# A decoder block on one core: the order of the first stage

## The chip, the cores and the metric

The kernel runs on one NeuronCore of a Trainium2 chip, as one program. The metric is the time of one execution on the device in microseconds (us); the median of three runs of the kernel before is 739.22 us (739.21 to 740.53). Everything is computed in float32. TensorE multiplies in its fp32r format, so each float32 operand is split into a high part (a rounded copy) and a low part (the operand minus the high part), and a product is three matmuls: high by high, high by low, low by high.

## The reference

One pre-norm decoder layer over 8 batches of 128 tokens with 512 features:

```
attn = einsum('ds,td->st', w1, w2) * sparse_mask          # 512 x 512, from weights alone
x = x + gelu(einsum('bds,st->bdt', layernorm(x), attn) + b2)
x = x + cross_attention(layernorm(x), ctx, mask, wq, wk, wv, wo)   # 32 query heads, 8 key/value heads, rope
x = x + ffn(layernorm(x))                                 # gate, up and down with low-rank terms
```

In the first line after the weight product, `b` is the batch, `d` and `s` are features: each batch's 128 normalised tokens are multiplied by the masked 512 x 512 weight product. Queries come from the normalised `x`, keys and values from the context `ctx`.

## The kernel before, in words

The program is written engine by engine (sync queue SP, TensorE = PE, ScalarE = ACT, VectorE = DVE, GpSimd = POOL), with semaphores between them. Nothing schedules it: the order on each engine is the order in which the code is written, and each engine takes its instructions strictly in that order.

There are three stages. The first, up to about 81 us, is the one that the change touches. It does the following.

- Weights and context come in 256 KB chunks through a ring of four staging buffers (`stg`), loaded by SP. ACT writes the high part of each chunk (`chunk`), and DVE (chunks 0 to 7, semaphore `wlo`) or POOL (from chunk 8, semaphore `chunk_lo`) the low part; only then may the buffer be loaded again. Chunks 0 to 7 are w1 and w2, 8 to 15 the context (`cT_h`, `cT_l`), 16 the keys' weights of the first group, 17 to 20 the queries', 21 and 22 the values', 23 to 26 the output weights.
- The weight product: four steps of k with four column blocks of three matmuls each, into four PSUM banks. DVE multiplies each bank by the sparse mask `spm` (tile `atf`), ACT makes `at_h`, DVE makes `at_l` by a subtraction of two tiles that both lie in SBUF.
- For each batch b: DVE computes mean and variance (`norm_stats(0, b)`, three instructions), POOL the inverse root (`rstd`), DVE the normalised `xn` (`norm_a(1, b)`), PE transposes it in four blocks (`transpose_a(1, b)`), ACT and DVE split the transposed tile (`split_a`), PE multiplies it by `at_h` and `at_l` (12 matmuls and one for the bias), ACT applies gelu, POOL adds the result to `xres`, and the second norm goes the same way, written (2, b), into `xT` again.
- Projections: `project(t)` is 12 matmuls for one tile t of 512 tokens. The first seven tiles are done in the first stage: keys and four query heads of tokens 0 to 511 (the first half), then keys and the first query head of the second half. DVE rotates each (`rope`, three instructions), POOL adds the two halves of the rotation (`add_rope`).

The loop `for b in range(B + LAG)` with B = 8 and LAG = 3 carries all of this on every engine, so that the second norm of batch b - 3 goes beside the first product of batch b. `early_tiles` says after which step b PE does which projections, `early_chunks` which chunks ACT and POOL split in step b. The second stage is the attention, 64 slots of one key/value head and one batch, from 80.9 us on; the first slot waits until the needed projections are rotated (`rope_add`). The third is the feed-forward part.

## Time and profile before

| | |
|---|---|
| median of 3 runs | 739.22 us (739.21 to 740.53) |
| the profiled execution, its own time | 739.78 us |
| its span in the trace | 737.7 us |
| busy in the span: PE / DVE / ACT / POOL | 704.4 / 515.2 / 302.6 / 359.0 us |
| mean granted TensorE clock | 0.993 |
| first slot of the attention begins | 80.94 us |

The span runs from the first to the last instruction in the trace; 2.1 us of the execution lie outside it. In the rows below, a time in brackets behind "idle before" is how long the engine had nothing in hand just ahead of the row, and the arrow names what it waited for. PE rows last longer than the distance to the next row, since matmuls are pipelined; the distance between starts is what one costs.

### The profile page before, as it was taken

How to read it: one execution, taken by the hardware profiler on the slowest of the kernel's cores; microseconds unless marked ns; L12 is line 12 of the kernel's file. 1: busy time of each engine (PE TensorE's matmuls, PEld its weight loads, DVE VectorE, ACT ScalarE, POOL GpSimd, SP SyncE). 2: the span in 40 equal slices, each digit the busy share in tenths (PEclk: the TensorE clock that was granted, in tenths of full speed). 3: DMA queues.
4: the chain of work that ended last, by engine and by line, in shares of the span. 5: the costliest groups of instructions: out<-in, count | busy, mean ns of one | idle time of the engine just before them, and what ended most of it. 6: DMA issues, size and time to landing. Idle time of an engine off the chain costs nothing. (4 is left out here: it accounts for less than half of the span.)

```text
span 737.7 us, 11793 instructions
## 1 busy us (share of the span) xinstructions
PE 704.4 (95%) x3624; PEld 584.0 (79%) x3624; DVE 515.2 (70%) x1304; ACT 302.6 (41%) x903; POOL 359.0 (49%) x299
## 2 busy tenths in 40 slices
PE   6799999999999999999999999999999999978895
PEld 5567888888888888888888888888888878755664
DVE  5867666666765766666656666676666668999976
ACT  4552344253434334335343434334333347634331
POOL 1688534354744433545524444455343424566552
PEclk9999999999999999999999999999999999999998
DMA  8532101111111000102110010121110042000011
GB/s 301 167 86 87 44 30 29 30 43 29 52 51 43 28 29 15 57 28 57 43 30 28 28 43 28 29 71 43 30 29 1 1 136 60 1 0 1 0 58 57
DMA packets 19630, 35.50 MB, mean 48 GB/s; under 512 B 2635, under 2 KB 3659, under 8 KB 19587
## 3 DMA queue, kind: packets, MB, share of 16 engines
q1 hardware_dynamic: 19587, 35.01, 15.8%
q8 instruction: 17, 0.28, 0.2%
q14 instruction: 26, 0.21, 0.1%
HBM read 32.91 MB, written 2.10 MB: 47 GB/s over the span
## 5 line engine op out<-in xcount | busy, mean ns | idle before, releaser
L1240 POOL TENSOR_TENSOR pr<-pr,rc 128x512 f32<-128x512 f32 x64 | 66.6, 1041 | 294.3 <-DVE rc L1054 294.3
L725 ACT CAST pT_h<-ps 128x512 fp32r<-128x512 f32 x64 | 37.6, 587 | 242.2 <-PE ps L511 242.2
L995 DVE TENSOR_TENSOR pT_l<-ps,pT_h 128x512 fp32r<-128x512 f32 x64 | 44.2, 691 | 101.6 <-ACT pT_h L725 101.6
L261 PE MATMUL ps<-wo_h,o_h 128*128 128x512 f32 x256 | 105.9, 414 | 2.6 <-DVE o_l L1018 2.3
L1211 POOL TENSOR_TENSOR qr<-qr,rot 128x512 f32<-128x512 f32 x80 | 102.5, 1288 | 9.9 <-DVE rot L944 9.8
L763 ACT ACTIVATE pr<-pr,nmx 128x128 f32<-128x128 f32 x256 | 99.7, 393 | 12.7 <-DVE nmx L1035 12.7
L261 PE MATMUL ps<-xT_h,wq_h 128*128 128x512 f32 x256 | 104.1, 407 | 0.8 <-DVE rot L944 0.7
L263 PE MATMUL ps<-wo_h,o_l 128*128 128x512 f32 x256 | 100.8, 394 | 0.0
L263 PE MATMUL ps<-xT_h,wq_l 128*128 128x512 f32 x256 | 100.2, 391 | 0.0
L262 PE MATMUL ps<-wo_l,o_h 128*128 128x512 f32 x256 | 100.2, 391 | 0.0
L262 PE MATMUL ps<-xT_l,wq_h 128*128 128x512 f32 x256 | 99.7, 389 | 0.0
L500 PEld LDWEIGHTS ps<-qr 128*128 128x128 f32 x512 | 66.9, 191 | 5.2
L500 PE MATMUL ps<-qr 128*128 128x128 f32 x512 | 67.4, 274 | 0.0
L941 DVE TENSOR_TENSOR qr<-ps,cst 128x512 f32<-128x512 f32 x80 | 55.2, 690 | 14.4 <-PE ps L263 13.5
L1035 DVE CUSTOM_DVE_ANT_0 pr<-ps,maskq 128x128 f32<-128x128 f32 x256 | 58.5, 284 | 3.2 <-issue 3.2
L261 PEld LDWEIGHTS ps<-wo_h,o_h 128*128 128x128 f32 x256 | 48.2, 188 | 12.5 <-DVE o_l L1018 3.9
L263 PEld LDWEIGHTS ps<-wo_h,o_l 128*128 128x128 f32 x256 | 48.0, 188 | 10.9
L263 PEld LDWEIGHTS ps<-xT_h,wq_l 128*128 128x128 f32 x256 | 48.0, 188 | 10.4
L261 PEld LDWEIGHTS ps<-xT_h,wq_h 128*128 128x128 f32 x256 | 48.3, 189 | 10.0 <-issue 1.8
L943 DVE TENSOR_TENSOR rot<-ps,cst 64x512 f32<-64x512 f32 x80 | 55.4, 692 | 1.1
L944 DVE TENSOR_TENSOR rot<-ps,cst 64x512 f32<-64x512 f32 x80 | 54.7, 684 | 1.1
L262 PEld LDWEIGHTS ps<-wo_l,o_h 128*128 128x128 f32 x256 | 48.3, 189 | 8.7
(160 smaller groups left out, 1543.9 us busy)
## 6 DMA issues: line engine op xcount, KB each, us to landing
stg<-in_stream SPq DMA_DIRECT2D x96, 256.0 KB, 2.6
xres<-in_x SPq DMA_DIRECT2D x8, 256.0 KB, 7.0
out<-ost SPq DMA_DIRECT2D x8, 256.0 KB, 2.1
spm<-in_spmask SPq DMA_DIRECT2D x1, 1024.0 KB, 8.7
g_raw<-in_w1q SPq DMA_DIRECT2D x1, 688.0 KB, 4.1
g_raw<-in_w3q SPq DMA_DIRECT2D x1, 688.0 KB, 7.6
bg_raw<-in_bg_rows SPq DMA_DIRECT2D x1, 516.0 KB, 8.9
bu_raw<-in_bu_rows SPq DMA_DIRECT2D x1, 516.0 KB, 11.0
```

What stands on the lines that cost most here:

```text
L261: pe.matmul(dst, a_hi, b_hi, start=first, stop=False)
L262: pe.matmul(dst, a_hi, b_lo, start=False, stop=False)
L263: return pe.matmul(dst, a_lo, b_hi, start=False, stop=last)
L500: mm = pe.matmul(scores[:, n % 2, h, :], qr[:, n // 4 % 2, 1 + h, cols], qr[:, n // 4 % 2, 0, cols], start=True, stop=True)
L763: last = act.activation(pr[:, n % 2, h, :], pr[:, n % 2, h, :], ACT.Exp, bias=nmx[:, n % 2, h:h + 1], scale=-1.0, accum_out=rs[:, n % 2, h ...
L941: dve.tensor_tensor(qr[:, half % 2, e, :].rearrange("p (b s) -> p b s", b=4), src, table(0, DK, cosT), ALU.mult)
L943: dve.tensor_tensor(dst[0:h], src[h:DK], table(h, DK, sinT), ALU.mult)
L944: dve.tensor_tensor(dst[h:DK], src[0:h], table(0, h, sinT), ALU.mult).then_inc(rope_mul, 1)
L995: dve.tensor_tensor(pT_l[:], ps[:, 4, :], f(pT_h[:]), ALU.subtract).then_inc(pT_lod, 1)
L1035: last = dve.tensor_tensor_reduce(pr[:, n % 2, h, :], scores[:, n % 2, h, :], maskq[:, b, :], -1.0, HIGHEST, ALU.add, ALU.min, nmx[:, n % ...
L1211: pool.tensor_tensor(qr[:, half % 2, e, :], qr[:, half % 2, e, :], rot[:, t % 2, :], ALU.add)\
L1240: pool.tensor_tensor(pr[:, n % 2], pr[:, n % 2], rc[:, n % 2, :].rearrange("p (h a) -> p h a", a=1) .to_broadcast([P, HG, P]), ALU.mult).t ...
```

## The change: what it does

It touches the first stage alone, and no instruction's kind or size, except that one `at_l` subtraction moves from DVE to POOL.

- SP: `b2` is loaded after the mask `spm`; the first four context chunks are loaded ahead of batches 4 to 7 of `x`, the next four behind them, and the attention mask last. The context chunks are taken in another order: the four of the first half of the tokens, then the four of the second.
- PE: the transposes of batches 0 and 1 stand ahead of the last quarter of the weight product; batches 0 and 1 are multiplied together, k by k; the transpose of batch 2 stands between. The two key tiles are projected first (after steps 4 and 6), then the query tiles. The first two slots wait for six rotated tiles instead of five.
- DVE: the order below; quarter 1 of `at_l` is POOL's. ACT: the splits of batches 0 and 1 first, then `at_h`, with one context chunk between and `b2` behind.
- POOL: `at_l` quarter 1 first; `add_rope` of a step stands one step later and ahead of the chunks.

On DVE, from the end of the statistics of batch 3 on, before (`b_s` is the bias' split, `atf` the masked product and `at_l` its low part, `xT_l` the low part of a transposed batch, `xn` a normalised batch):

```order
L912 TENSOR_TENSOR b_s<-b_raw,b_s 32x512 [waits b2_hi]
L917 TENSOR_TENSOR atf<-ps,spm 128x512 [waits wprod,in_spm]
L917 TENSOR_TENSOR atf<-ps,spm 128x512 [waits wprod] x3
L920 TENSOR_TENSOR at_l<-atf,at_h 128x512 [waits at_hid] x2
L895 TENSOR_TENSOR xT_l<-ps,xT_h 128x4x128 [waits tr_hi]
L920 TENSOR_TENSOR at_l<-atf,at_h 128x512 [waits at_hid] x2
L880 TENSOR_SCALAR xn<-xres,mv,rstd 128x512 [waits tr,powd]
L895 TENSOR_TENSOR xT_l<-ps,xT_h 128x4x128 [waits tr_hi]
L880 TENSOR_SCALAR xn<-xres,mv,rstd 128x512 [waits tr,powd]
```

and now:

```order
L933 TENSOR_TENSOR xT_l<-ps,xT_h 128x4x128 [waits tr_hi]
L947 TENSOR_TENSOR atf<-ps,spm 128x512 [waits wprod,in_spm]
L933 TENSOR_TENSOR xT_l<-ps,xT_h 128x4x128 [waits tr_hi]
L947 TENSOR_TENSOR atf<-ps,spm 128x512 [waits wprod]
L952 TENSOR_TENSOR at_l<-atf,at_h 128x512 [waits at_hid]
L947 TENSOR_TENSOR atf<-ps,spm 128x512 [waits wprod] x2
L952 TENSOR_TENSOR at_l<-atf,at_h 128x512 [waits at_hid] x2
L918 TENSOR_SCALAR xn<-xres,mv,rstd 128x512 [waits tr,powd]
L972 TENSOR_TENSOR b_s<-b_raw,b_s 32x512 [waits b2_hi]
L918 TENSOR_SCALAR xn<-xres,mv,rstd 128x512 [waits tr,powd]
```

Batch 0's split moves ahead of the mask products, one `at_l` is gone, and the bias' low part stands between the norms of batches 2 and 3.

On POOL, from the second inverse root on (`cT_l` is the low part of a context chunk), now:

```order
L1255 TENSOR_TENSOR rstd<-vep,cst 128x2 [waits vepd]
L1268 TENSOR_TENSOR at_l<-atf,at_h 128x512 [waits at_hid]
L1248 TENSOR_TENSOR cT_l<-stg,cT_h 128x512 [waits chunk_hi] x4
L1255 TENSOR_TENSOR rstd<-vep,cst 128x2 [waits vepd]
L1276 TENSOR_TENSOR xres<-xres,yb 128x512 [waits gel]
```

Before, the same rows stood there without the second: `at_l` is new at the head of the four context chunks.

On PE, at the end of the stage, the transpose of batch 7's second norm (`cst,xn`) and what follows it up to the first slot (`qr`), without the rows that only go on with a product; before:

```order
L427 MATMUL ps<-cst,xn 128x128 [waits tr_lo,xnd]
L427 MATMUL ps<-cst,xn 128x128 x3
L261 MATMUL ps<-cT_h,wk_h 128x512 [waits rope_mul,chunk_lo]
...
L261 MATMUL ps<-xT_h,wq_h 128x512 [waits rope_mul,tr_lo,chunk_lo]
...
L500 MATMUL ps<-qr 128x128 [waits rope_add]
```

and now:

```order
L441 MATMUL ps<-cst,xn 128x128 [waits tr_lo,xnd]
L441 MATMUL ps<-cst,xn 128x128 x3
L262 MATMUL ps<-xT_h,wq_h 128x512 [waits rope_mul,tr_lo,chunk_lo]
...
L532 MATMUL ps<-qr 128x128 [waits rope_add]
L532 MATMUL ps<-qr 128x128 x3
```

The key tile of the second half, which needs no transposed `x`, no longer stands between that transpose and the query tile that reads it.

The diff (the parts that only make a helper of what stood inline are cut):

```diff
-        early_tiles = {B - 1: [0], B: [1, 2], B + 1: [3, 4], B + 2: [5, 6]}
+        early_tiles = {4: [0], 6: [1], 7: [2], 8: [3], 9: [4, 5], 10: [6]}
         PRE = 4
+        chunks_by = [CH_A + PRE, CH_A + 6, CH0, CH0 + 2, CH0 + 3, CH0 + 4, CH0 + 5, CH0 + 7, CH0 + 8, CH0 + 9,
+                     CH0 + CH_EVEN, CH0 + CH_EVEN]
 
         def early_chunks(b):
 
-            rest, steps = CH0 + CH_EVEN - CH_A - PRE, B + LAG - 1
-            return range(CH_A + PRE + rest * min(b, steps) // steps,
-                         CH_A + PRE + rest * min(b + 1, steps) // steps)
+            return range(chunks_by[b], chunks_by[b + 1])
+
+        early_order = [(0, 0), (1, 0)] + [(0, e) for e in range(1, TE)] + [(1, e) for e in range(1, TE)]
+
+        def tile_of(t):
+
+            return early_order[t] if t < 2 * TE else (t // TE, t % TE)
...
+            def load_ctx(c):
+                hf, k = divmod(c - CH_A, KC)
+                load_chunk(c, src=stream[CH_A + 2 * k + hf])
...
-            sp.dma_start(b2_raw[:], b2).then_inc(in_b2, 16)
             for b in range(2, 4):
                 sp.dma_start(xres[:, b, :], x[b]).then_inc(in_x[b], 16)
             sp.dma_start(spm[:], spmask.rearrange("(m p) t -> p m t", p=P)).then_inc(in_spm, 16)
+            sp.dma_start(b2_raw[:], b2).then_inc(in_b2, 16)
+            for c in range(CH_A, CH_A + PRE):
+                load_ctx(c)
             for b in range(4, B):
                 sp.dma_start(xres[:, b, :], x[b]).then_inc(in_x[b], 16)
+            for c in range(CH_A + PRE, CH0):
+                load_ctx(c)
             sp.dma_start(maskq[:], mask.rearrange("b q k -> q b k")).then_inc(in_mask, 16)
-            for c in range(CH_A, 4 * RING):
-                load_chunk(c)
...
-            for k in range(KC):
+            def weight_product(k):
+
                 pe.wait_ge(chunk_hi, 2 * k + 2)
                 pe.wait_ge(wlo, 2 * k + 2)
...
+            def mix(b, k):
+
+                cols = slice(b * S, (b + 1) * S)
+                three(pe, ps[:, 6 + b % 2, :], xT_h[:, k, cols], xT_l[:, k, cols],
+                      at_h[:, k, :], at_l[:, k, :], k == 0, False)
+
+            def mix_bias(b):
+
+                pe.matmul(ps[:, 6 + b % 2, :], ones[:], b2_s[:], start=False, stop=True).then_inc(ymm, 1)
...
+            for k in range(KC - 1):
+                weight_product(k)
             pe.wait_ge(in_cst, 16)
             transpose_a(1, 0)
             transpose_a(1, 1)
-
-
-            for b in range(B + LAG):
-                if 0 < b and b + 2 < B:
+            weight_product(KC - 1)
+
+
+            for k in range(KC):
+                if k == 1:
+                    pe.wait_ge(at_lop, 1)
+                else:
+                    pe.wait_ge(at_lod, max(k, 1))
+                for b in range(2):
+                    if k == 0:
+                        pe.wait_ge(tr_lo, place_a[1, b] + 1)
+                    mix(b, k)
+                if k == 2:
+                    transpose_a(1, 2)
+            pe.wait_ge(b2_lo, 1)
+            mix_bias(0)
+            mix_bias(1)
+
+            for b in range(1, B + LAG):
+                if b + 2 < B:
                     transpose_a(1, b + 2)
                 if b >= LAG:
                     transpose_a(2, b - LAG)
-                if b < B:
+                if 2 <= b < B:
                     pe.wait_ge(tr_lo, place_a[1, b] + 1)
-                    if b >= 2:
-                        pe.wait_ge(gel, b - 1)
-                    cols = slice(b * S, (b + 1) * S)
+                    pe.wait_ge(gel, b - 1)
                     for k in range(KC):
-                        if b == 0:
-                            pe.wait_ge(at_lod, k + 1)
-                        three(pe, ps[:, 6 + b % 2, :], xT_h[:, k, cols], xT_l[:, k, cols],
-                              at_h[:, k, :], at_l[:, k, :], k == 0, False)
-                    if b == 0:
-                        pe.wait_ge(b2_lo, 1)
-                    pe.matmul(ps[:, 6 + b % 2, :], ones[:], b2_s[:], start=False, stop=True)\
-                      .then_inc(ymm, 1)
-                if b == 0:
-                    transpose_a(1, 2)
+                        mix(b, k)
+                    mix_bias(b)
                 for t in early_tiles.get(b, []):
                     project(t, None)
...
-                    pe.wait_ge(rope_add, at(TE * (n // 4) + TE, TPT, turn))
+                    pe.wait_ge(rope_add, at(TE * (n // 4) + TE, TPT, turn) if n >= FIRST else TE + 1)
...
-            act.wait_ge(in_b2, 16)
-            act.wait_ge(ones_d, 1)
-            act.copy(b2_s[:], b2_raw[:]).then_inc(b2_hi, 1)
-            for m in range(KC):
-                act.wait_ge(attd, m + 1)
-                act.copy(at_h[:, m, :], atf[:, m, :]).then_inc(at_hid, 1)
...
             split_a(1, 0)
             split_a(1, 1)
-            for c in range(CH_A, CH_A + PRE):
+            split_at(0)
+            split_at(1)
+            chunk(CH_A)
+            split_at(2)
+            split_at(3)
+            act.wait_ge(in_b2, 16)
+            act.wait_ge(ones_d, 1)
+            act.copy(b2_s[:], b2_raw[:]).then_inc(b2_hi, 1)
+            for c in range(CH_A + 1, CH_A + PRE):
                 chunk(c)
...
+            def mask_product(m):
+
+                dve.wait_ge(wprod, m + 1)
+                dve.tensor_tensor(atf[:, m, :], ps[:, m, :], spm[:, m, :], ALU.mult).then_inc(attd, 1)
+
+            def split_at(m):
+
+                dve.wait_ge(at_hid, m + 1)
+                dve.tensor_tensor(at_l[:, m, :], atf[:, m, :], f(at_h[:, m, :]), ALU.subtract)\
+                   .then_inc(at_lod, 1)
...
             norm_a(1, 0)
             norm_a(1, 1)
             for b in range(2, 4):
                 dve.wait_ge(in_x[b], 16)
                 norm_stats(0, b)
+            split_a(1, 0)
+            dve.wait_ge(in_spm, 16)
+            mask_product(0)
+            split_a(1, 1)
+            mask_product(1)
+            split_at(0)
+            mask_product(2)
+            mask_product(3)
+            split_at(2)
+            split_at(3)
+            norm_a(1, 2)
             dve.wait_ge(b2_hi, 1)
             dve.tensor_tensor(b2_s[32:64, :], b2_raw[32:64, :], f(b2_s[32:64, :]), ALU.subtract)\
                .then_inc(b2_lo, 1)
-            dve.wait_ge(in_spm, 16)
-            for m in range(KC):
-                dve.wait_ge(wprod, m + 1)
-                dve.tensor_tensor(atf[:, m, :], ps[:, m, :], spm[:, m, :], ALU.mult).then_inc(attd, 1)
-            for m in range(KC):
-                dve.wait_ge(at_hid, m + 1)
-                dve.tensor_tensor(at_l[:, m, :], atf[:, m, :], f(at_h[:, m, :]), ALU.subtract)\
-                   .then_inc(at_lod, 1)
-                if m == 1:
-                    split_a(1, 0)
-            norm_a(1, 2)
-            split_a(1, 1)
...
                 if b < 2:
-                    for i in (4 + 2 * b, 5 + 2 * b):
-                        dve.wait_ge(in_x[i], 16)
-                        norm_stats(0, i)
+                    dve.wait_ge(in_x[4 + 2 * b], 16)
+                    norm_stats(0, 4 + 2 * b)
                 if b + 2 < B:
                     split_a(1, b + 2)
+                if b < 2:
+                    dve.wait_ge(in_x[5 + 2 * b], 16)
+                    norm_stats(0, 5 + 2 * b)
...
             inverse_a(0)
             inverse_a(1)
+            pool.wait_ge(at_hid, 2)
+            pool.tensor_tensor(at_l[:, 1, :], atf[:, 1, :], f(at_h[:, 1, :]), ALU.subtract).then_inc(at_lop, 1)
             for c in range(CH_A, CH_A + PRE):
                 chunk(c)
             for b in range(B + LAG):
@@ -1227,10 +1279,12 @@
                     pool.wait_ge(vepd, B + b)
                     pool.tensor_tensor(rstd[:, 1, b - 1:b], vep[:, 1, b - 1:b], minus_half[:, 0:1], ALU.pow)\
                         .then_inc(powd, 1)
+                for t in early_tiles.get(b - 1, []):
+                    add_rope(t, None)
                 for c in early_chunks(b):
                     chunk(c)
-                for t in early_tiles.get(b, []):
-                    add_rope(t, None)
+            for t in early_tiles[B + LAG - 1]:
+                add_rope(t, None)
```

## Rows read from the trace of the kernel before

**Rows 1.** Busy time by stretch: PE, PEld, DVE, ACT, POOL, clock, DMA share, GB/s

```profile
18.80:33.00 14.20, 10.29 (x44) 7.26 (x42) 12.77 (x28) 9.68 (x17) 8.69 (x8) 0.88 0.61 189
33.00:58.40 25.40, 24.34 (x115) 17.79 (x115) 18.33 (x39) 12.91 (x23) 23.05 (x22) 1.00 0.35 94
...
80.90:640.00 559.10, 556.42 (x3008) 474.54 (x3007) 372.67 (x1085) 233.18 (x786) 258.60 (x220) 1.00 0.13 38
```

**Rows 2.** Timeline of PE in the first stage: start, length, engine, line, operation

```profile
16.11 0.39 PE L261 MATMUL ps<-w_h 128*128 128x512 f32 x1
...
18.83 1.03 PE L427 MATMUL ps<-cst,xn 128*128 128x128 f32 x8
22.83 0.50 PE L261 MATMUL ps<-at_h,xT_h 128*128 128x512 f32 x1 [2.96 <-DVE xT_l L895]
...
24.61 0.63 PE L261 MATMUL ps<-at_h,xT_h 128*128 128x512 f32 x1
...
27.75 1.09 PE L427 MATMUL ps<-cst,xn 128*128 128x128 f32 x8
...
32.99 0.66 PE L427 MATMUL ps<-cst,xn 128*128 128x128 f32 x4 [0.94 <-DVE xn L880]
...
46.65 0.66 PE L427 MATMUL ps<-cst,xn 128*128 128x128 f32 x4 [0.75 <-DVE xn L880]
...
54.58 0.66 PE L427 MATMUL ps<-cst,xn 128*128 128x128 f32 x4 [0.31 <-DVE xn L880]
...
58.38 0.50 PE L261 MATMUL ps<-cT_h,wk_h 128*128 128x512 f32 x1
...
61.21 0.60 PE L427 MATMUL ps<-cst,xn 128*128 128x128 f32 x4
...
80.94 1.05 PE L500 MATMUL ps<-qr 128*128 128x128 f32 x8
```

**Rows 3.** PE and its granted clock in one short stretch: PE, clock, DMA

```profile
25.45:27.15 1.70, 1.70 (x5) 0.50 0.33 36
```

**Rows 4.** Timeline of DVE between the weight product and batch 4's norm

```profile
18.43 2.48 DVE L917 TENSOR_TENSOR atf<-ps,spm 128x512 f32<-128x512 f32 x4 [1.23 <-DMA spm<-in_spmask]
20.83 1.28 DVE L920 TENSOR_TENSOR at_l<-atf,at_h 128x512 fp32r<-128x512 f32 x2
...
24.95 0.93 DVE L880 TENSOR_SCALAR xn<-xres,mv,rstd 128x512 f32<-128x512 f32 x1
25.80 0.68 DVE L872 BATCH_NORM_STATS2 stats<-xres 128x6 f32<-128x512 f32 x1
...
29.06 0.69 DVE L895 TENSOR_TENSOR xT_l<-ps,xT_h 128x512 fp32r<-128x512 f32 x1 [1.16 <-ACT xT_h L693]
...
32.30 0.64 DVE L880 TENSOR_SCALAR xn<-xres,mv,rstd 128x512 f32<-128x512 f32 x1
```

**Rows 5.** Timeline of ACT: the copy behind the transpose of batch 2

```profile
28.45 0.58 ACT L693 CAST xT_h<-ps 128x512 fp32r<-128x512 f32 x1 [2.23 <-PE ps L427]
```

**Rows 6.** Timeline of POOL: the four context chunks, and one rotation's add

```profile
24.31 5.18 POOL L1198 TENSOR_TENSOR cT_l<-stg,cT_h 128x512 fp32r<-128x512 f32 x4 [6.54 <-ACT cT_h L671]
...
80.19 1.28 POOL L1211 TENSOR_TENSOR qr<-qr,rot 128x512 f32<-128x512 f32 x1 [0.83 <-DVE rot L944]
```

**Rows 7.** Timeline of DVE in the feed-forward stage

```profile
668.88 2.71 DVE L1111 SCALAR_TENSOR_TENSOR lacc<-gate,a2c,lacc 128x512 f32<-128x512 f32 x2
671.51 1.78 DVE L983 TENSOR_TENSOR xs_l<-xs_f,xs_h 128x512 fp32r<-128x512 f32 x1
```

**Rows 8.** Timeline of POOL beside rows 7

```profile
667.59 3.44 POOL L1298 TENSOR_TENSOR gsum<-gsum,gate 128x512 f32<-128x512 f32 x2
670.99 1.74 POOL L1304 TENSOR_TENSOR lacc<-lacc,prod 128x512 f32<-128x512 f32 x1
```

**Rows 9.** Timeline of DVE: the first of a rotation's three instructions

```profile
61.41 0.69 DVE L941 TENSOR_TENSOR qr<-ps,cst 128x512 f32<-128x512 f32 x1 [2.46 <-PE ps L263]
```

**Rows 10.** DMA issues of the page: size, us from issue to landing

```profile
spm<-in_spmask SPq DMA_DIRECT2D x1, 1024.0 KB, 8.7
```

14 lines of the change are left out of this document (9 added, 5 removed).

## The prediction

> **What bounds the kernel now.** I read the stretches first, then the timelines of PE, DVE, ACT and POOL up to 84 us side by side. From 80.9 to 640 us PE is busy 556.4 of 559.1 us [rows 1]: what shifts the first slot of the attention, at 80.94 [rows 2], shifts the end by as much. The change touches nothing behind it, so I only ask when that slot begins. Between 18.8 and 33.0 us PE works 10.3 of 14.2 us, while DVE has 12.8 [rows 1]. PE idles 2.96 us ahead of batch 0's product and 0.94 ahead of batch 4's transpose [rows 2], both times for DVE. The first gap costs twice: matmuls then take 0.63 us instead of 0.39 [rows 2] and the granted clock is 0.50 [rows 3], that is 1.2 instead of 2.4 GHz; the gap of 0.94 had no such effect. From 33.0 to 58.4 PE is nearly full, and POOL too, 23.1 of 25.4 us [rows 1]. The work on PE is the same before and after; only gaps and clock count.
>
> **The first part: up to batch 4's transpose** (32.99 before [rows 2]). A weight quarter is 12 matmuls. Three quarters end at 16.11 [rows 2], the transposes of batches 0 and 1 come next. A copy on ACT starts 0.70 us behind its four transposes (27.75 to 28.45) and takes 0.58 [rows 2, 5]; so DVE can split batch 0 at 17.4 and is done at 18.05. The mask `spm` landed 8.7 us after its issue [rows 10] and held DVE up until 18.43 [rows 4]; it is issued some 0.5 us earlier now, so I start the mask products at 18.05 (18.4 if nothing is gained). Costs start to start on DVE: mask product 0.60 (2.40 for four), `at_l` or a split 0.62 (1.25 for two), a norm 0.46, the statistics of a batch 1.02.
> - Four mask products, batch 1's split and `at_l` 0: 2.40 + 0.62 + 0.62, with 0.1 for hand-overs: DVE reaches `at_l` 2 at 21.8. PE can start batches 0 and 1 at 20.55, as `at_l` 0 is done; it waited until 22.83 before.
> - POOL takes `at_l` 1 at 20.5 and then, without a pause, the four context chunks, whose first ACT has ready at 21.0. Before, POOL began with them at 24.31 [rows 6], when DVE had finished its own `at_l` work at 23.9.
>
> Here lies the step that decides. DVE's next five operations, `at_l` 2, `at_l` 3, the norm of batch 2, the low part of the bias and the norm of batch 3, all read SBUF only, and each would now run beside a POOL operation that does too. What that costs stands in rows: the norm at 24.95 lay beside POOL's first context chunk (24.31 to 25.60) and took 0.93, not 0.54, ending 0.28 behind the chunk [rows 4, 6]. In the feed-forward stage three such operations stand in a row on DVE, the last of the very kind of `at_l`: 2.71 for two, then 1.78, against 0.69 for one alone; POOL's beside them take 1.72 and 1.74 instead of 1.29 [rows 7, 8]. They take turns: each DVE operation waits for one of POOL's, and ends 0.5 behind it (a norm 0.28).
> - So on POOL: `at_l` 1 to 21.85, then the chunks to 23.55, 25.25, 26.75 and 28.45 (1.70 each, 1.50 beside a norm). On DVE: `at_l` 2 to 22.3, `at_l` 3 to 24.0, norm 2 to 25.5, the bias to 27.2, norm 3 to 28.7. Without turns norm 3 would be done at 24.7. The turns cost 4.0.
> - Then statistics of batch 4, split of batch 2, statistics of 5 and 6, split of 3, statistics of 7: 4 x 1.02 + 2 x 0.62 = 5.3, to 34.0. The norm of batch 4 meets a chunk on POOL again (0.9 instead of 0.46): transpose at **34.9**, 1.9 later than before.
> - Without any turn: 24.7, plus 0.45 of waiting for the split of batch 2 (1.16 before at 29.06 [rows 4]), 5.3, and the norm: 31.3, which is 1.65 earlier than before.
>
> The Trainium skill, page "SBUF — State Buffer", section "Who interferes with whom", says that VectorE and GpSimd share a pair of ports as an exclusive lock: a DVE operation with two SBUF inputs, or a single-source one in a two-port mode, and a GpSimd operation that reads SBUF block each other whole, and whoever issues first has it. Rows 7 and 8 agree that they block; they add that the two alternate. By issue order alone, DVE's queued operations would pay about once, which is the third case below; mask products and the splits of `xT`, which read PSUM, pay nothing by the page, and in my sum neither.
>
> **The clock.** PE has both first products done at about 27.4 (28.3 with turns) and the transpose of batch 3 by 29.1. It then stands still until 34.9 (31.3 without turns): 5.8 or 3.7 us, each more than the 2.96 after which the clock fell. A fall costs 8 matmuls by some 0.2 us: 1.5. The fall of before is in its 32.99 already, and DVE paced that stretch. Between nothing and 2.5 (a restart as slow as the kernel's own), I take **1.5**.
>
> **The middle.** With the key tiles behind steps 4 and 6, the norms that were late at 46.65 and 54.58 (0.75 and 0.31 [rows 2], with the transposes' drain 1.35) have 2.8 us of cover: **-1.35**. POOL gets up to two chunks and an addition a step, 4.5 us at most, as before; it stays a little ahead of PE.
>
> **The end.** From the query tiles on (58.38) to 80.94, less the two key tiles of 2.83 each (58.38 to 61.21 [rows 2]), before took 16.9. Now, counted from the end of batch 7's product: tile 2 until 2.8, transpose and tile 3 until 6.0. DVE rotates tile 2 (three operations of 0.70 each [rows 9], 2.1), splits, takes the last statistics and norms batch 6 only by 7.2: PE waits 1.2. Transpose, tiles 4 and 5 until 13.2, batch 7's transpose until 13.5. Nothing covers its split now: transposes to copy 0.70, copy 0.6, split 0.6, so tile 6 starts at 15.1 and ends at 17.9. The rotation of tile 5 stands behind that split: 17.2, its addition 1.28 [rows 6]: the slot starts at 18.6. That is **+1.65**.
>
> **The queues.** SP: batches 4 to 7 of `x` stand behind four context chunks that wait for `wlo` until 13.5; landing about 8.7 us behind an issue by 16, they are there at 25, before they are needed. Costed at nothing; it costs if they land after 28. The mask of the attention moves behind the context, 50 us ahead of its use. ACT has gaps all over the stage and hides its new order.
>
> **Sum.** +1.9 + 1.5 - 1.35 + 1.65 = **+3.7**: slot 0 at 84.6, and the profiled execution 739.78 + 3.7 = 743.5. The median lay 0.56 below the profiled one: **742.9**. With the bounds (clock 0 to 2.5, mask 0 to +0.4, one collision less -1.2) this case alone spans 741.3 to 744.6.
>
> **Rivals.**
> - *The turns are covered* (0.18). If POOL's chunks come later, or these forms don't block, the transpose is at 31.3: -1.65 + 1.5 - 1.35 + 1.65 = +0.15, **739.4**, no change. For: the form of 32 rows and a norm beside an inverse root show no such delay. Against: the same kind of operation at 671.51 [rows 7].
> - *They block once or twice* (0.13): DVE keeps its turn through queued operations. The first part is then -0.4 to +0.7, the sum +1.4 to +2.5: **741.2**.
> - *Faster* (0.17): no turns, and the clock holds, since gaps near 1 us don't lower it and PE no longer has the one of 2.96; and DVE, 1.65 ahead, still hides the split of batch 7 and the last norms, so that the end costs nothing. -1.65 - 1.35 = -3.0: **736.2**. It decides if norm 3 ends before 25 us. Against: PE outruns DVE by 3.7 us right after, and nothing stands between that transpose and tile 6.
> - The change doesn't move what it says: the order is fixed by the code, so none.
>
> **Chances.** The forecast 0.52, the others as given. A difference under 0.2% (1.5 us) can't be told from no change. Faster is the third rival, 0.17. Same is the first rival and 0.03 of the second: 0.21. Slower 0.62. The range leaves out the faster case and little above: 738.2 to 744.9.
>
> **What would show it.** Right: DVE's `at_l` 3 and the two norms take over 0.9 us each between 22 and 29 us, PE idles 5 us or more from 29, its clock falls behind that, and PE waits 1 us or more behind batch 7's last transpose. Wrong at the deciding step: these five operations take 0.55 to 0.7 us and batch 4's norm is done by 32. If slot 0 starts before 80 us the end was mis-sized too; if it starts at 84 and the time is still 739, PE's queue behind it had room that I deny.

## The result and the profile after

The median of the changed kernel is 746.76 us (745.52 to 747.88, 4 runs) against 739.22 (738.41 to 740.53, 4 runs): a ratio of 1.01, with a 95% interval of 1.0078 to 1.0122. The prediction was 742.9, with a range up to 744.9: the direction was right, but the time lies above the range, and the change is twice as large as forecast (7.5 us for 3.7). The profiled execution took 747.88 us; its span is 745.6, against 737.7 before.

Busy time of the kernel after by stretch (columns as in [rows 1]):

```profile
18.80:33.00 14.20, 8.67 (x38) 5.75 (x36) 13.84 (x22) 9.15 (x17) 9.69 (x8) 1.00 0.57 189
33.00:60.00 27.00, 23.70 (x102) 17.96 (x102) 18.96 (x37) 10.03 (x18) 20.57 (x21) 0.87 0.27 79
35.50:39.80 4.30, 4.30 (x12) 3.32 (x12) 3.41 (x7) 1.48 (x3) 4.30 (x6) 0.50 0.46 122
```

Between 18.8 and 33.0 us PE now works 8.67 us instead of 10.29, and DVE 13.84 instead of 12.77 [rows 1], though it has only 22 operations there, not 28. From 35.5 to 39.8 us the granted clock is 0.50, that is 1.2 instead of 2.4 GHz. The timeline of PE in the kernel after (start, length, engine, line, operation, idle before):

```profile
20.26 0.50 PE L262 MATMUL ps<-at_h,xT_h 128*128 128x512 f32 x1 [0.58 <-DVE at_l L952]
...
34.59 1.11 PE L441 MATMUL ps<-cst,xn 128*128 128x128 f32 x4 [5.45 <-DVE xn L918]
35.36 0.77 PE L262 MATMUL ps<-at_h,xT_h 128*128 128x512 f32 x1
35.93 0.63 PE L263 MATMUL ps<-at_l,xT_h 128*128 128x512 f32 x1
...
40.90 1.09 PE L441 MATMUL ps<-cst,xn 128*128 128x128 f32 x8
...
46.57 0.66 PE L441 MATMUL ps<-cst,xn 128*128 128x128 f32 x4 [0.79 <-DVE xn L918]
...
53.20 1.03 PE L441 MATMUL ps<-cst,xn 128*128 128x128 f32 x8
58.35 0.66 PE L441 MATMUL ps<-cst,xn 128*128 128x128 f32 x4 [0.92 <-DVE xn L918]
...
68.66 0.50 PE L262 MATMUL ps<-xT_h,wq_h 128*128 128x512 f32 x1
...
76.05 0.66 PE L441 MATMUL ps<-cst,xn 128*128 128x128 f32 x4 [1.19 <-DVE xn L918]
...
84.08 0.47 PE L262 MATMUL ps<-xT_h,wq_h 128*128 128x512 f32 x1 [1.45 <-issue]
87.39 1.16 PE L532 MATMUL ps<-qr 128*128 128x128 f32 x8 [0.33 <-POOL qr L1261]
```

The pair of transposes behind batch 4's, in the kernel before:

```profile
36.79 1.09 PE L427 MATMUL ps<-cst,xn 128*128 128x128 f32 x8
```

Set against this row and [rows 2], four points of the program give the account. The first product starts 2.57 us earlier (20.26 for 22.83). Batch 4's transpose is 1.60 later (34.59 for 32.99), behind an idle time of 5.45. From it to the next pair of transposes (40.90) PE takes 6.31 us; before, the pair stood at 36.79, 3.80 behind it. The difference, 2.51, is the low clock: matmuls start every 0.43 us from 35.93 on, not every 0.23. From the pair to tile 2 (68.66) it takes 27.76, where before had 21.59 (36.79 to 58.38) and now two key tiles of 2.83 stand in it as well: 27.25, so +0.51. From tile 2 to slot 0 it takes 18.73, before 22.56 less the same 5.66, 16.90: +1.83. Together slot 0 starts at 87.39 instead of 80.94: **+6.45**.

The timelines of DVE and POOL show the deciding step in the kernel after:

```profile
21.49 2.40 DVE L952 TENSOR_TENSOR at_l<-atf,at_h 128x512 fp32r<-128x512 f32 x2
23.82 1.50 DVE L918 TENSOR_SCALAR xn<-xres,mv,rstd 128x512 f32<-128x512 f32 x1
25.35 1.65 DVE L972 TENSOR_TENSOR b_s<-b_raw,b_s 32x512 fp32r<-32x512 f32 x1
27.03 1.40 DVE L918 TENSOR_SCALAR xn<-xres,mv,rstd 128x512 f32<-128x512 f32 x1
...
33.60 0.94 DVE L918 TENSOR_SCALAR xn<-xres,mv,rstd 128x512 f32<-128x512 f32 x1
```

```profile
20.33 1.30 POOL L1268 TENSOR_TENSOR at_l<-atf,at_h 128x512 fp32r<-128x512 f32 x1 [2.54 <-ACT at_h L724]
21.58 6.57 POOL L1248 TENSOR_TENSOR cT_l<-stg,cT_h 128x512 fp32r<-128x512 f32 x4
```

All but the first of DVE's five queued operations are lengthened: two `at_l` take 2.40 instead of 1.28 [rows 4], the norms 1.50 and 1.40, the bias 1.65, and POOL's four chunks 6.57 instead of 5.18 [rows 6]. The row of 2.40 holds both `at_l`: the first takes 0.69 us, the second, from 22.10 on, 1.79.

The rest of the 7.9 us of span lies almost wholly at the very end. The attention adds almost nothing to the shift. Then, in the last 12 us of the program, the granted clock differs; here that stretch of before, then of after:

```profile
725.70:737.70 12.00, 6.68 (x20) 4.49 (x20) 5.02 (x8) 1.64 (x2) 0.00 (x0) 0.84 0.24 87
```

```profile
733.60:745.60 12.00, 7.43 (x20) 5.30 (x18) 4.26 (x6) 0.59 (x1) 0.00 (x0) 0.64 0.24 87
```

and the place where it begins, PE's last wait, first before, then after:

```profile
726.38 0.50 PE L261 MATMUL ps<-g_h,gs_h 88*128 88x512 f32 x1 [2.90 <-DVE gs_l L1118]
```

```profile
733.01 0.79 PE L262 MATMUL ps<-g_h,gs_h 88*128 88x512 f32 x1 [2.94 <-DVE gs_l L1168]
```

The wait is the same, but from its end to the end of the span it is 11.32 us before (726.38 to 737.7) and 12.59 after (733.01 to 745.6): **+1.27**, with the same 20 matmuls in the last 12 us.

### The profile page after: what moved, and what is told of

Read it like the earlier page. It is cut to its first block and busy times, and to the rows that moved or that the text cites. A ratio compares the mean times of both kernels' runs of the same rounds, so it can differ in the third digit from the quotient of the medians.

```text
span 745.6 us, 11792 instructions
## 1 busy us (share of the span) xinstructions
PE 706.1 (95%) x3624; PEld 585.5 (79%) x3624; DVE 519.6 (70%) x1303; ACT 302.7 (41%) x903; POOL 360.7 (48%) x300
```

## The experiments

Twelve kernels ran, four at a time beside the kernel before. All times are given as ratios to it in the same job. Slot 0 is the start of the first slot of the attention in the profiled run. "Rest" is the span less slot 0.

| kernel | ratio (95%) | first product | batch 4's transpose | slot 0 | rest |
|---|---|---|---|---|---|
| before | 1 | 22.83 | 32.99 | 80.94 | 656.8 |
| after | 1.0100 (1.0078 to 1.0122) | 20.26 | 34.59 | 87.39 | 658.2 |
| pool_waits | 1.0068 (1.0043 to 1.0093) | 21.59 | 35.16 | 88.31 | 658.5 |
| waits_act | 1.0033 (1.0020 to 1.0046) | 20.79 | 32.36 | 84.34 | 656.2 |
| first_part | 1.0030 (1.0014 to 1.0046) | 20.11 | 31.67 | 81.61 | 657.3 |
| norm_first | 1.0030 (1.0016 to 1.0044) | 21.64 | 31.97 | 86.09 | 655.1 |
| fill | 1.0066 (1.0041 to 1.0092) | 20.80 | 35.20 | 85.99 | 656.9 |
| first_part_fill | 1.0034 (1.0017 to 1.0051) | 21.94 | 33.56 | 86.35 | 655.9 |
| before_fill | 1.0005 (0.9986 to 1.0023) | 22.81 | 31.74 | 80.84 | 656.0 |
| keys_late | 1.0037 (1.0021 to 1.0053) | 22.23 | 36.60 | 87.17 | 656.3 |
| before_keys | 1.0038 (1.0016 to 1.0060) | 22.38 | 32.83 | 83.43 | 658.2 |
| key_rotation_later | 1.0076 (1.0050 to 1.0103) | 20.32 | 34.65 | 86.35 | 656.6 |
| rope_behind | 1.0123 (1.0095 to 1.0151) | 21.24 | 35.60 | 89.34 | 658.6 |
| one_key | 1.0051 (1.0030 to 1.0072) | 21.19 | 31.51 | 87.50 | 657.1 |

The first product's start varies between profiles of kernels that are alike up to there (20.1 to 22.2 us in the eleven with the changed first part; in six of them DVE waited 0.29 to 1.27 us for the mask's load ahead of its first mask product, in after and four others it didn't; what moves it in these is not shown). So lengths say more than places: from the first product to batch 4's transpose 14.33 us in after, and from there to slot 0 52.80, in before 47.95. The rest varies from 655.1 to 658.6.

Each kernel has one profile, and lengths differ between profiles too. The kernels after, keys_late, key_rotation_later and rope_behind have the same code up to the pair of transposes behind batch 4's, and PE stands idle alike ahead of batch 4's (5.45 or 5.46 us). Yet from there to that pair they take 6.31, 5.86, 6.19 and 5.32 us, since the low clock lasts for 11, 8, 10 or 6 matmuls. What decides that is not shown. A difference of 1 us between two profiles in this stretch is therefore no finding by itself.

### Are the turns real, and what hides behind them?

**pool_waits**: POOL starts its four chunks only when DVE has normed batch 3.

```diff
+            pool.wait_ge(xnd, 4)
             for c in range(CH_A, CH_A + PRE):
                 chunk(c)
```

> The changed kernel, but POOL starts its four context chunks only when DVE has done the norm of batch 3, so none of DVE's five SBUF operations has a POOL operation beside it. If they take turns with POOL (my theory), the two at_l subtractions take 1.3 us together instead of 2.4, the norms 0.55 instead of 1.4 to 1.5, the bias' low part 0.69 instead of 1.65; the norm of batch 3 ends near 25 instead of 28.4, batch 4's transpose moves from 34.6 to about 31 to 32, slot 0 from 87.4 to 84 to 85, the time from 746.8 to 743 to 744. Rival, that their lengths come from something else (the operands, the bias' 32 rows): the lengths stay, and POOL's later chunks only cost; 747 or more.

The turns are gone, as the timelines of DVE, POOL and ACT in pool_waits show:

```profile
22.83 1.30 DVE L952 TENSOR_TENSOR at_l<-atf,at_h 128x512 fp32r<-128x512 f32 x2
24.05 0.54 DVE L918 TENSOR_SCALAR xn<-xres,mv,rstd 128x512 f32<-128x512 f32 x1
24.62 0.68 DVE L972 TENSOR_TENSOR b_s<-b_raw,b_s 32x512 fp32r<-32x512 f32 x1
...
32.76 0.69 DVE L933 TENSOR_TENSOR xT_l<-ps,xT_h 128x512 fp32r<-128x512 f32 x1 [2.92 <-ACT xT_h L718]
```

```profile
25.96 4.99 POOL L1248 TENSOR_TENSOR cT_l<-stg,cT_h 128x512 fp32r<-128x512 f32 x4 [2.98 <-DVE xn L918]
```

```profile
29.83 0.62 ACT L703 CAST cT_h<-stg 128x512 fp32r<-128x512 f32 x1 [2.74 <-DMA stg<-in_stream]
...
32.15 0.58 ACT L718 CAST xT_h<-ps 128x512 fp32r<-128x512 f32 x1
```

The five operations take their undisturbed lengths, 3.05 us from the start of the first to the end of the last (6.94 in after). And yet batch 4's transpose is at 35.16, 13.57 behind the first product, only 0.76 less than in after, and slot 0, expected at 84 to 85, comes at 88.31. Another chain ends there now. POOL starts its chunks 4.37 us behind the first product (1.32 in after), so it frees the staging buffers later, ACT waits 2.74 us for the next load, and the copy of batch 3, which is written behind two such chunks, holds DVE up for 2.92. In after this chain did not bind: DVE has no idle time between 21.5 and 35.5 us, and ACT's copy of batch 3 waited for PE, not for a load:

```profile
29.18 0.59 ACT L718 CAST xT_h<-ps 128x512 fp32r<-128x512 f32 x1 [0.24 <-PE ps L441]
```

**waits_act**: the same, and ACT takes those two chunks behind the split of batch 3.

```diff
-                for c in early_chunks(b):
+                for c in list(early_chunks(0)) * (b == 1) + list(early_chunks(b)) * (b > 0):
                     chunk(c)
```

> The run pool_waits showed the turns gone (norm of batch 3 done at 25.9, not 28.4), and batch 4's transpose still at 35.2: DVE waited 2.9 us for ACT's copy of batch 3, which stands behind two context chunks that were loaded late because POOL freed their buffers late. Here the same kernel with those two chunks behind that copy on ACT. Theory of two chains (turns, then load): DVE splits batch 3 by 30, batch 4's transpose is at 31.5 to 32.5, the clock falls less or not at all, slot 0 at 83.5 to 85, 3 us before that of pool_waits. Rival, POOL's own queue (its inverse root behind four chunks, done at 31.6) is the bound: the transpose at 32.5 to 33.5, gain 2 us or less.

The transpose comes 11.57 us behind the first product, 2.0 less than in pool_waits and 2.8 less than in after, and slot 0 at 84.34, 4.0 earlier than in pool_waits. So the wait on POOL ended the turns and at the same time lengthened the chain through the staging ring: alone it brought 0.8 us, with that chain relieved on ACT 2.8. One turn is still in waits_act, at the norm of batch 4, which takes 1.48 us instead of 0.54:

```profile
30.83 1.48 DVE L918 TENSOR_SCALAR xn<-xres,mv,rstd 128x512 f32<-128x512 f32 x1 [0.18 <-POOL rstd L1255]
```

PE still stood idle for 4.06 us ahead of the transpose, and the clock fell.

**first_part**: waits_act with the projections where they stood before the change (the edit of keys_late, below).

> The kernel after with its turns on SBUF avoided (GpSimd's context chunks wait until VectorE has normed batch 3), ScalarE's next two chunks behind the split of batch 3, and the projections where they stood before the change. It is waits_act without the early keys. Theory (the early keys cost 1.8 to 2.5 us, the idle PE before batch 4 and the fall of the clock the rest): batch 4's transpose at 32.4 as in waits_act, slot 0 at 84.34 less 1.8 to 2.5 = 81.8 to 82.5, so 1 to 1.5 us behind the kernel before, time 740.0 to 741.0. Rival (the keys are harmless once the turns are gone, and cost only together with them): slot 0 stays at 84.3, time 742.7.

Slot 0 came at 81.61, 0.2 us ahead of what the theory said. From batch 4's transpose to slot 0 it takes 49.94, 2.04 less than in waits_act, and 1.72 of that lie behind the next pair of transposes (37.78 here, 38.79 there), where the early keys are. The times don't show this gain: the ratios are 1.0030 and 1.0033, each good to some 1 us. So the times show that most of the loss goes with the turns and the ring (from 1.0100 to 1.0033, 5.0 us; in the two profiles 3.1 at slot 0 and 2.0 behind it), and only the profiles show what the keys add once the turns are gone. In first_part the ratio leaves 2.2 us, the profile 0.7 us of slot 0. What the rest is isn't shown; the idle time of 4.02 us and the fall of the clock behind it are still there. Though its first product starts 2.7 us before that of before, it still isn't the faster kernel.

### What does the clock cost?

**fill**: the kernel after, with matmuls whose result nobody uses ahead of batch 4's transpose.

```diff
+                if b == 2:
+                    for _ in range(22):
+                        pe.matmul(ps[:, 1, :], at_h[:, 0, 0:P], at_h[:, 1, :], start=True, stop=True)
                 if b + 2 < B:
                     transpose_a(1, b + 2)
```

> The changed kernel with 22 more matmuls (5 us at full clock) on PE ahead of batch 4's transpose, into a PSUM bank that nobody uses then; they are extra work whose result is dropped. PE stands idle there for 5.45 us. If the idle time costs the clock (my theory), matmuls of batch 2's product keep 0.23 us from start to start instead of 0.43, the stretch from that transpose to the next pair shrinks from 6.3 to about 3.9 us, and slot 0 comes 1.5 to 2.5 us earlier: 744.5 to 745.3. Rival, that the clock is no matter because DVE or POOL paces the stretch behind: slot 0 within 0.5 us of 87.4, time 746 to 747.

The timeline of PE in fill:

```profile
35.20 0.66 PE L441 MATMUL ps<-cst,xn 128*128 128x128 f32 x4 [0.46 <-DVE xn L921]
38.97 0.66 PE L441 MATMUL ps<-cst,xn 128*128 128x128 f32 x4
40.50 0.66 PE L441 MATMUL ps<-cst,xn 128*128 128x128 f32 x4 [0.87 <-DVE xn L921]
```

No matmul of batch 2's product is slow, and the next transpose is 3.77 behind batch 4's, as before (3.80), not 5.32 to 6.31 as in the four kernels with the idle time. Then 0.87 is waited. To slot 0 it takes 50.79 instead of 52.80: of 2.5 us that the low clock cost at its place in after, 2.0 reach the first slot in these two profiles. By the times fill is 2.5 us below after, at the edge of what the intervals can tell.

**first_part_fill**: first_part with 14 such matmuls at the same place.

> As first_part, with 14 matmuls whose result nobody uses ahead of batch 4's transpose, so that PE stands still for some 1 us instead of 4 (about 3.2 us of work more, all in PE's idle time). Theory (the fall of the clock costs 1.5 to 2.5 of what first_part has left): no matmul of 0.63 behind batch 4's transpose, slot 0 at 80.0 to 80.6, time 738.5 to 739.3, level with the kernel before or a little below. Rival (PE then outruns VectorE and GpSimd, and the gain comes back as waits at the next transposes, as in part in the fill run): slot 0 at 81.5 to 82, time 740.5.

The rival was true, and more than that. The product behind the filled gap ran at full clock, and then PE ran into what DVE and POOL had not done yet: three waits of 0.73, 1.27 and 1.72 us followed, and behind the second of them the granted clock was 0.50 after all (40.5 to 42.0 us). From batch 4's transpose to slot 0 it takes 52.79, where first_part without the filling takes 49.94. The fall was not avoided but moved. The 2.85 us more are those of one profile: by the times the two kernels are level (1.0034 and 1.0030), so the filling gained nothing and cost nothing that they can tell.

**before_fill**: the kernel before with 10 such matmuls in the gap of 2.96 us.

```diff
             transpose_a(1, 1)
+            for _ in range(10):
+                pe.matmul(ps[:, 6, :], w1_h[:, 0, 0:P], w2_h[:, 0, :], start=True, stop=True)
```

> The kernel before with 10 matmuls whose result nobody uses in the gap of 2.96 us ahead of batch 0's product, nothing else. Theory of the prediction (VectorE paced this stretch, so the low clock there cost nothing): batch 4's transpose stays at 33.0 with a longer wait, slot 0 at 80.9, time 739.2, no change. Rival (the low clock delays the transpose of batch 2, behind batch 0's product, by 1.4 us, ScalarE's copy of it with that, for which VectorE idled 1.16 us ahead of its split, and so the norm of batch 4): the transpose of batch 4 at 31.9 to 32.3, slot 0 at 79.8 to 80.2, time 738.1 to 738.5.

The timelines of DVE and of PE in before_fill:

```profile
27.83 0.68 DVE L897 TENSOR_TENSOR xT_l<-ps,xT_h 128x512 fp32r<-128x512 f32 x1
...
33.66 1.37 DVE L882 TENSOR_SCALAR xn<-xres,mv,rstd 128x512 f32<-128x512 f32 x1
```

```profile
31.74 0.66 PE L427 MATMUL ps<-cst,xn 128*128 128x128 f32 x4 [1.27 <-DVE xn L882]
...
37.02 0.66 PE L427 MATMUL ps<-cst,xn 128*128 128x128 f32 x4 [0.84 <-DVE xn L882]
...
80.84 1.05 PE L502 MATMUL ps<-qr 128*128 128x128 f32 x8
```

Each theory had half of it. The low clock did cost something at its place: the split of batch 2 starts at 27.83 instead of 29.06 [rows 4], without its wait, and batch 4's transpose is 1.25 us earlier. But slot 0 stays where it was (80.84). A norm of batch 5 now lies beside POOL and takes 1.37, new waits come, and the gain is gone by the first slot. POOL works without a pause from 30 to 41 us in both kernels, and its addition at 38.03 in before stands at 38.07 in before_fill. That POOL keeps the time here is read from this, not tested.

### What do the early keys cost?

**keys_late**: the kernel after with the projections in the order of before.

```diff
-        early_tiles = {4: [0], 6: [1], 7: [2], 8: [3], 9: [4, 5], 10: [6]}
+        early_tiles = {B - 1: [0], B: [1, 2], B + 1: [3, 4], B + 2: [5, 6]}
...
-            return early_order[t] if t < 2 * TE else (t // TE, t % TE)
+            return divmod(t, TE)
```

> The changed kernel with the projections of the first stage where they stood before (keys of the first half after step 7, keys of the second between batch 7's last transpose and its query tile), the rest of the change kept. My sum said that the early key tiles save 1.35 us in the middle and cost 1.65 at the end: +0.3 for taking them back would be -0.3. The trace says otherwise, the middle gained nothing (waits of 0.79 and 0.92 us at 46.6 and 58.4): by it, taking them back gives 1.8 us at the end and between 0 and 1 us in the middle: slot 0 at 84.5 to 85.6, 744 to 745. Rival, that they are neutral: 746.5.

**before_keys**: the kernel before with the early keys alone (tables and rotations as in the change).

> The kernel before with only the early key projections (tiles after steps 4 and 6, six rotated tiles before the first slot, chunk and rotation order of the change). By my sum +0.3 (739.5). By the changed kernel's trace +1.8 at the end and 0 to +0.5 in the middle: 741 to 741.5, slot 0 at 82.7 to 83.3. Rival, that they help where the rest of the first stage is not late: 738 or less.

From the pair of transposes behind batch 4's to slot 0 it takes 44.71 us in keys_late (42.46 to 87.17) and 46.49 in after: the early keys cost 1.78. In before_keys it takes 45.50 (37.93 to 83.43), in before 44.15: 1.35. The waits of 0.92, 1.19, 1.45 and 0.33 that after shows from 58.35 on stand in before_keys too (0.96, 1.19, 1.45, 0.33) and not in keys_late, so they belong to this edit. The wait of 0.79 at 46.57 stands in keys_late (0.80 at 48.14) and not in before_keys, so the early keys don't make it. It isn't in every kernel with the new first part either: rope_behind, below, has the same code up to there and no such wait. Slot 0 of before_keys is 2.49 later than that of before; the other 1.14 lie ahead of the pair, where PE waits 2.52 us for the norm of batch 4 and the clock falls. The edit also takes the context chunks earlier; whether that is the cause is open. By ratios keys_late is 0.0063 below after, 4.7 us, with the two intervals taken together 2.7 to 6.7. That is more than 1.8; the rest of the two spans differs by another 1.9 (658.2 and 656.3), and the sum of both lies within.

**rope_behind**: the rotations of the key tiles on DVE behind the statistics of their step.

```diff
-                for t in early_tiles.get(b - 1, [])[:1]:
+                for t in early_tiles.get(b - 1, [])[:1] if b not in (5, 7) else []:
                     rope(t, None)
...
                     norm_stats(1, b - 1)
+                if b in (5, 7):
+                    for t in early_tiles.get(b - 1, []):
+                        rope(t, None)
```

> The changed kernel with DVE's rotation of each key tile behind the splits, the statistics and the norm of its step, not ahead of them. If the rotation (2.1 us) is what makes the transpose of batch 3's second norm late (PE waits 0.92 us at 58.4), the wait goes and slot 0 comes 0.7 to 1.0 us earlier: 745.8 on the first chip's scale. Rival, that the norm waits for POOL's chain: the wait stays.

It became worse. The timeline of PE in rope_behind, and a norm of DVE:

```profile
40.92 1.09 PE L441 MATMUL ps<-cst,xn 128*128 128x128 f32 x8
...
58.69 0.66 PE L441 MATMUL ps<-cst,xn 128*128 128x128 f32 x4 [2.31 <-DVE xn L918]
```

```profile
43.44 0.54 DVE L918 TENSOR_SCALAR xn<-xres,mv,rstd 128x512 f32<-128x512 f32 x1
```

The rotation now stood (55.65 to 57.7) still ahead of the norm of the next step, for which this transpose waits, and DVE idled at the place that it had left. The wait grew from 0.92 to 2.31, and behind it eight matmuls ran at the low clock. The edit did not take away what it meant to.

The profile shows something else ahead of the edit's place. The pair stands 5.32 us behind batch 4's transpose and not 6.31, the norm at 43.44 takes its undisturbed 0.54 us, and the wait of 0.79 is missing. The group of eight transposes that is at 53.20 in after comes 16.58 us behind batch 4's here, and 18.61 there, with the same code.

**key_rotation_later**: the rotation of the first key tile one step later, behind that norm, on DVE and POOL alike.

```diff
-                for t in early_tiles.get(b - 1, [])[:1]:
+                for t in [0] if b == 6 else early_tiles.get(b - 1, [])[:1] if b != 5 else []:
                     rope(t, None)
```

> The kernel after with the rotation of the first key tile, on VectorE and its addition on GpSimd, one step later: behind the norm of batch 3 (second norm) instead of ahead of the splits of step 5. In the kernel after, PE waits 0.92 us for that norm (transpose at 58.35), and the rotation (53.40 to 55.5) stands ahead of the splits that it could have had at about 54.5. Theory (the rotation's place is what makes that norm late): the transpose at about 57.4 with no wait or under 0.2, slot 0 at 86.4 to 86.6, time about 0.9 below the kernel after: 745.2 to 746.0. Rival (the key tile's 2.83 us themselves push the pair of transposes behind it and DVE's splits with them, wherever the rotation stands): the wait stays 0.7 or more, slot 0 at 87.3.

The timeline of PE in key_rotation_later, and of DVE:

```profile
57.30 0.66 PE L441 MATMUL ps<-cst,xn 128*128 128x128 f32 x4
```

```profile
54.39 1.29 DVE L933 TENSOR_TENSOR xT_l<-ps,xT_h 128x512 fp32r<-128x512 f32 x2 [3.27 <-ACT xT_h L718]
56.61 0.55 DVE L918 TENSOR_SCALAR xn<-xres,mv,rstd 128x512 f32<-128x512 f32 x1
57.07 0.69 DVE L989 TENSOR_TENSOR qr<-ps,cst 128x512 f32<-128x512 f32 x1
```

In the kernel after, the same operations are in this order:

```profile
53.40 0.69 DVE L989 TENSOR_TENSOR qr<-ps,cst 128x512 f32<-128x512 f32 x1 [2.21 <-PE ps L264]
...
55.53 1.29 DVE L933 TENSOR_TENSOR xT_l<-ps,xT_h 128x512 fp32r<-128x512 f32 x2
...
57.75 0.55 DVE L918 TENSOR_SCALAR xn<-xres,mv,rstd 128x512 f32<-128x512 f32 x1
```

The wait of 0.92 is gone, and the way from batch 4's transpose to slot 0 is 51.70 instead of 52.80; 0.97 of that lie behind the group of eight (53.13 here, 53.20 in after). The rotation's place is shown to be the cause of this wait. The ratios, 1.0076 and 1.0100, fit this but can't show it by themselves.

### Two attempts to have the norm of batch 4 early

**norm_first**: as waits_act, with the projections late, the inverse root of batches 4 and 5 ahead of POOL's fourth chunk, and on DVE the norm of batch 4 ahead of the statistics of 6 and 7.

```diff
-            for c in range(CH_A, CH_A + PRE):
+            pool.wait_ge(xnd, 4)
+            for c in range(CH_A, CH_A + 3):
                 chunk(c)
+            inverse_a(2)
+            chunk(CH_A + 3)
...
+                if b == 1:
+                    norm_a(1, 4)
+                    for i in (6, 7):
+                        dve.wait_ge(in_x[i], 16)
+                        norm_stats(0, i)
```

> A version of the changed kernel without its late points: POOL takes the context chunks behind the norm of batch 3 and the inverse root of batches 4 and 5 ahead of the last of them; DVE norms batch 4 ahead of the statistics of 6 and 7; ACT's two chunks stand behind the copy of batch 3; projections where they stood before. Theory: batch 4's transpose at 30 to 31, PE idle there 2 us or less, no fall of the clock, slot 0 at 79 to 80.5: 1 to 2 us faster than the kernel before (0.998 to 0.997 of it). Rival, that POOL's chain or the loads hold batch 2 to 4's products back instead: slot 0 at 81 to 82, no gain.

The timeline of PE in norm_first:

```profile
31.97 0.66 PE L441 MATMUL ps<-cst,xn 128*128 128x128 f32 x4 [2.81 <-DVE xn L918]
37.80 0.66 PE L441 MATMUL ps<-cst,xn 128*128 128x128 f32 x4 [1.96 <-DVE xn L918]
39.73 0.66 PE L441 MATMUL ps<-cst,xn 128*128 128x128 f32 x4 [1.28 <-DVE xn L918]
```

The idle time fell to 2.81 us, and the product behind it ran at full clock. But the next transposes waited 1.96 and 1.28, behind these the clock fell (0.52 from 42 to 44 us), and from batch 4's transpose to slot 0 it takes 54.12: what was gained ahead of it was lost behind it. Slot 0, expected at 79 to 80.5, came at 86.09.

**one_key**: norm_first with one key tile early (behind step 4, its rotation behind the statistics) and the other behind the query tiles.

> As norm_first, but with the key tile of the first half after step 4, the query tiles from step 7 on, and the key tile of the second half left between batch 7's last transpose and its query tile; the rotation after step 4 stands behind the statistics. Theory: the waits of 0.75 and 0.31 in the middle are covered and the end stays covered too: 0.5 to 1.5 us faster than norm_first. Rival, that DVE's queue at the end decides: the same as norm_first.

The key tile covered the wait of 1.72 us that norm_first has at 51.70, but its rotation stood again ahead of the norm that PE waits for (2.31 us, at 58.08), as in rope_behind. Slot 0 came at 87.50, and the kernel, expected 0.5 to 1.5 us below norm_first, is 0.2% above it.

## Why the prediction was right in direction and half in size

Three steps of the sum failed. The middle, put at -1.35, came out at +0.51; the clock, put at +1.5, at +2.51; and what lies behind slot 0, put at nothing, at +1.5. Step by step, for the profiled executions, one of each kernel:

| term | predicted | measured |
|---|---|---|
| up to batch 4's transpose | +1.9 | +1.60 |
| clock | +1.5 (0 to 2.5) | +2.51 |
| middle | -1.35 | +0.51 |
| end | +1.65 | +1.83 |
| behind slot 0 | 0 | +1.5, of it 1.27 in the last 12 us |
| span | +3.7 | +7.9 |

The bounds that the forecast names for its own case (clock, mask, one collision less) add up to 740.2 to 744.3, not to 741.3 to 744.6; the measured 746.76 lies outside both.

- **The turns** stood as forecast. `at_l` 2 and 3 were to end at 24.0 and ended at 23.9; the norm of batch 2 at 25.5 (25.3), the bias at 27.2 (27.0), the norm of batch 3 at 28.7 (28.4). The Trainium skill, page "SBUF — State Buffer", section "Who interferes with whom", has the two engines share a pair of ports as an exclusive lock. The runs agree: with POOL held back (pool_waits) the same five operations take 1.30, 0.54, 0.68 and 0.55. As in rows 7 and 8, the two engines alternated, and four of the five queued operations paid, the one of 32 rows too (1.65 for 0.68). The first, `at_l` 2, took its usual 0.69. From the first to the last the five take 3.89 us more than in pool_waits; the forecast had 4.0.
- **What the account of the turns missed**: it said that without any turn the transpose would be at 31.3. pool_waits had it at 35.16, since holding POOL back lengthens the ring's chain. With that relieved it is 32.36 and 31.67. The forecast for after was not touched. Of the 3.6 us that it put on the turns, the wait alone brought back 0.8, and with ACT's order changed 2.8; with the 0.94 that the norm of batch 4 still pays in waits_act (1.48 for 0.54) that is an estimate of 3.7.
- **The clock** was the right mechanism, and in this execution too small a size. The row of before from which I took "8 matmuls by some 0.2 us" was a restart in which the first matmuls behind the gap still ran fast. In after, the transposes themselves ran slowly (1.11 instead of 0.66) and 11 matmuls with them: 2.5 at the place, the upper end of my bounds, of which fill shows 2.0 to reach slot 0. In three other profiles of the same code it was 1.5, 2.1 and 2.4 (the pair at 5.32, 5.86 and 6.19 us, for 3.80), so 1.5 is the low end of what happens and not impossible. And the sentence that the fall of before cost nothing, because DVE paced that stretch, was wrong as it stood: DVE itself waited for PE's slow product (before_fill, 1.25 us). It came out right for the sum by luck, since the gain is given back later.
- **The middle failed by its sign.** The two waits for which I claimed cover did go: the transposes of 46.65 and 54.58 before [rows 2] start without a wait now, in the group of eight at 53.20 and behind the second key tile. I didn't ask what the key tile moves on DVE. Its rotation, three operations of 0.7 us, stands ahead of the splits and of the next norm: +0.92 at 58.35, shown by key_rotation_later. And a norm that met POOL's chunk (1.62 us at 43.42) met it one step earlier in the program, ahead of the first key tile instead of behind it, so that 0.79 was waited at 46.57:

```profile
43.42 1.62 DVE L918 TENSOR_SCALAR xn<-xres,mv,rstd 128x512 f32<-128x512 f32 x1
```

```profile
43.46 1.29 POOL L1248 TENSOR_TENSOR wk_l<-stg,wk_h 128x512 fp32r<-128x512 f32 x1
```

- In before such a pair stood at 43.51 and 43.54. POOL's chunk had kept its time, while DVE and PE were a step late, so that it met the norm of batch 6 and not that of batch 7. This collision hangs on when the norm starts, as rope_behind shows: there the same norm took 0.54, and the way from the pair to the group of eight 11.26 us instead of 12.30. So of the +0.51 some 1.0 depends on timing that differs between profiles of the same code, and without it the middle would have been near -0.5, still 0.8 short of the forecast, for the wait of 0.92. The rule that I applied, "a wait with enough work put ahead of it is gone", holds only if the work put there does not itself give the late engine more to do.
- **The end** came out as worked (+1.83 for +1.65): waits of 1.19 (predicted 1.2), 1.45 for the uncovered split, and 0.33 for the addition of tile 5.
- **Behind slot 0** I denied any cost, and the attention kept to it (555.2 us from slot 0 to its end before, 555.4 after). The last 12 us did not: +1.27 by the clock. The rest of a span is 657.1 to 658.6 us in the six kernels whose last 12 us have a clock of 0.64, and 655.1 to 656.9 in all others (0.72 to 0.96). What decides between them is open: nothing in the code of that stretch differs, and no run was aimed at it. That the change causes it is not shown. The kernel before alone, in 29 executions beside the last four kernels, has spans from 734.8 us at a mean clock of 0.997 to 740.8 at 0.984, so executions of one kernel differ in mean clock by more than these two profiles do (0.993 and 0.987).
- **The rivals**: turns covered, or once or twice, and the faster one needed norms of 0.55 us; they and the bias took 1.40 to 1.65. They fell at the step that the prediction had named.

In sum, of the 4.2 us that the forecast lacked, 1.9 are the middle, 1.0 the clock and 1.5 what lies behind slot 0; the first part and the end, off by -0.3 and +0.2, nearly cancel. This account is that of two executions. The medians moved by 7.5 us, of which the forecast lacked 3.8, and how they share it out among the steps no run shows.

## What to carry to other kernels

An experiment that holds one engine back to free a resource can lengthen another chain (here the staging ring that GpSimd frees). Before reading its time as the price of the first, look at what the late engine waits for in it. Work moved ahead of a wait covers it only on the engine that waits: list what the moved step puts on the late engine as well, and where it stands in that engine's order. Compare the stretch ahead of the edit between kernels that have the same code there: how much it differs (here up to 2 us) says what a single profile can show. And bringing a start forward by 2.6 us is worth nothing if the next stage is paced by an engine that gets no work off its hands.

## What the runs showed of the chip that I had not expected

- The length of one gap does not decide whether the clock falls. Behind gaps of nearly the same length ahead of batch 4's transpose, 2.81 in norm_first and 2.82 in one_key, the product ran at 1.00 in the one and at 0.66 in the other; before_keys fell behind 2.52, rope_behind behind 2.31, first_part_fill behind 0.73 and 1.27 in a row.
- The price of a fall is not fixed, not even for the same code behind the same idle time of 5.45 or 5.46 us: 6, 8, 10 or 11 slow matmuls behind four slow transposes, 1.5 to 2.5 us.
- The norm of 128 x 512, alone 0.54 us, took 0.94, 1.40, 1.50 or 1.62 where POOL worked on SBUF beside it, and the same norm took 1.62 in after and 0.54 in rope_behind.
